# Vision-and-text block: both weighting halves of a unit in one quarter

## The edit

Quarter 1 of a unit now holds the weighting matmuls of both query halves, one behind the other; quarter 2 holds none. The waits inside `weigh`, the fills and the programs of the other engines are as before.

```diff
                     if prep and unit + 1 == UNITS:
                         scores(i + 1, 0, j, 1 - parity)
-                    if att and j in (1, 2):
-                        weigh(i, unit, parity, j - 1)
+                    if att and j == 1:
+                        weigh(i, unit, parity, 0)
+                        weigh(i, unit, parity, 1)
                     if q in FILLS:
```

## The computation

```python
h = tok(x)                                   # patch embedding, class token, positions
h = concatenate([h, txt], axis=1)            # (32, 807, 192)

def attn(x):                                 # of layernorm(h)
    q, k, v = split(x @ qkv_w.T + qkv_b)     # 12 heads of 16
    a = softmax(einsum("bhnd,bhmd->bhnm", q, k) * 16 ** -0.5)
    o = einsum("bhnm,bhmd->bhnd", a, v)
    return o.reshape(B, N, C) @ proj_w.T + proj_b

h = h + attn(layernorm(h))
h = h + soft_moe(layernorm(h))               # slots, gelu, experts, combine
```

## Where the time went without the edit

| | |
|---|---|
| time, median of 3 runs | 4133.36 us (4129.53 to 4142.29) |
| span of the profiled execution | 4141.0 us |
| TensorE matmul (PE) | 3957.9 us busy, 96% |
| TensorE weight load (PEld) | 2144.0 us, 52% |
| ScalarE (ACT) | 2512.1 us, 61% |
| VectorE (DVE) | 1871.2 us, 45% |
| GpSimd (POOL) | 494.8 us, 12% |
| chain that ended last | PE 94%, issue 2%, ACT 2%, DVE 1% |
| PE waits before scores (L484) | issue 74.3 us in 32 times, ACT probs 15.2 us in 31 times |

### Its profile

How to read it: one execution, slowest core, us unless ns; L and a number is a source line. 1 busy time by engine, 2 the same in 40 slices (tenths; PEclk the granted TensorE clock), 3 DMA queues, 4 the chain that set the end, 5 groups by cost and what they waited for, 6 DMA issues and landing times.

```text
span 4141.0 us, 78186 instructions
## 1 busy us (share of the span) xinstructions
PE 3957.9 (96%) x25984; PEld 2144.0 (52%) x25984; DVE 1871.2 (45%) x5500; ACT 2512.1 (61%) x3297; POOL 494.8 (12%) x357
## 2 busy tenths in 40 slices
PE   5999999999999999999999999999999999999996
PEld 3455555555554555555555545555545555545543
DVE  3354444444444444445444444544444444444433
ACT  0666666665666665666656566656566655666672
POOL 1111011111011110111110111110111101111100
PEclk6999999999999999999999999999999999999996
DMA  3322323232323232322223232323232223232220
GB/s 81 63 65 59 63 58 67 56 70 54 68 51 74 56 70 54 69 50 68 62 55 63 54 70 56 73 52 67 52 73 56 67 57 67 52 72 58 50 44 13
DMA packets 153753, 249.45 MB, mean 60 GB/s; under 512 B 24891, under 2 KB 127593, under 8 KB 153205
## 3 DMA queue, kind: packets, MB, share of 16 engines
q1 hardware_dynamic: 153204, 242.51, 27.9%
HBM read 163.01 MB, written 80.65 MB: 59 GB/s over the span
## 4 chain that ended last, share of the span: by engine, by line
PE 94%; issue 2%; ACT 2%; DVE 1%; SPq 0%; DMA 0%; POOL 0%; POOLq 0%; DVEq 0%; ACTq 0%
PE ps_o L500 27%; PE ps_s L484 27%; PE ps_a L380 8%; PE ps_a L399 7%; PE ps_c L425 4%; PE ps_a L383 4%; PE ps_a L413 3%; PE ps_c L438 2%; PE ps_c L471 2%; PE ps_c L458 2%; PE ps_c L432 2%; PE ps_a L392 1%; ACT probs L574 1%; PE ps_c L448 1%; PE ps_c L442 1%
## 5 line engine op out<-in xcount | busy, mean ns | idle before, releaser
L574 ACT ACTIVATE probs<-ps_s 115x808 f32<-115x808 f32 (+1 forms) x2688 | 2202.2, 842 | 1303.8 <-PE ps_s L484 1300.6
L484 PE MATMUL ps_s<-Qs,Ks 98*115 98x404 bf16 (+1 forms) x5376 | 1400.9, 356 | 93.5 <-issue 74.3
L500 PE MATMUL ps_o<-probs,v 115*17 115x404 f32 (+1 forms) x10752 | 1231.2, 528 | 0.9 <-ACT probs L574 0.9
L484 PEld LDWEIGHTS ps_s<-Qs,Ks 98*115 98x115 bf16 (+1 forms) x5376 | 606.5, 135 | 900.6 <-issue 551.5
L500 PEld LDWEIGHTS ps_o<-probs,v 115*17 115x17 f32 (+1 forms) x10752 | 181.4, 96 | 433.2 <-issue 413.2
L380 PE MATMUL ps_a<-w_conv_sb,xa_sb 128*108 128x192 f32 (+1 forms) x1792 | 360.4, 347 | 26.8 <-DVE h L697 18.4
L380 PEld LDWEIGHTS ps_a<-w_conv_sb,xa_sb 128*108 128x108 f32 (+1 forms) x1792 | 305.0, 181 | 104.0 <-DVE h L697 62.3
L399 PE MATMUL ps_a<-xnT,w_qk_sb 96*128 96x404 f32 x768 | 314.0, 532 | 4.5 <-ACT f L591 3.5
L1035 POOL TENSOR_TENSOR parts<-r,const 128x808 bf16<-128x808 f32 x96 | 168.6, 1756 | 1180.2 <-DVE r L715 1180.2
L711 DVE CAST parts<-f 128x404 bf16<-128x404 f32 x192 | 99.6, 519 | 428.8 <-ACT f L591 428.8
L1024 POOL TENSOR_TENSOR ve<-mv,const 117x7 f32<-117x7 f32 x32 | 6.7, 208 | 2104.2 <-DVE mv L767 2104.2
(11 more groups left out here) (119 smaller groups left out, 3405.4 us busy)
## 6 DMA issues: line engine op xcount, KB each, us to landing
scr_parts<-parts SPq DMA_DIRECT2D x96, 606.0 KB, 3.0
Qs<-scr_parts SPq DMA_DIRECT2D x576, 101.0 KB, 3.8
Ks<-scr_parts SPq DMA_DIRECT2D x576, 101.0 KB, 4.9
xa_sb<-in_x SPq DMA_DIRECT2D x32, 756.0 KB, 4.8
out<-y SPq DMA_DIRECT2D x32, 486.0 KB
xb_sb<-in_x SPq DMA_DIRECT2D x64, 189.0 KB, 5.1
out<-y SPq DMA_DIRECT2D x32, 60.8 KB
scr_shift<-in_no_shift SPq DMA_DIRECT2D x32, 37.9 KB, 2.2
```

Source lines behind the costliest of these rows:

```text
L484: last = mm(ps_s[0:rows(tile), n % 2, hf, 0:HF], Ks[:, (half + g) % 2, j, TS * tile:TS * tile + rows(tile)], Qs[:, (half + g) % 2, j, hf * ...
L500: last = mm(ps_o[32 * j:32 * j + HD + 1, hf, 0:HF], v[0:m, half, tile, 4 * g + j], probs[0:m, (half + unit) % 2, j, hf * HF:hf * HF + HF], ...
L574: nc.scalar.activation(probs[0:m, (half + unit) % 2, j].rearrange("p (a n) -> p a n", a=2), ps_s[0:m, n % 2, :, 0:HF], ACT.Exp).then_inc(s ...
```

## Timing with the edit

Change in run time: +1.0%.

The changed kernel took 4174.1 us (median of 4 runs, 4169.44 to 4191.0) against 4131.44 us (4128.07 to 4142.29) for the kernel before: ratio 1.0101, 95% interval 1.0066 to 1.0136. It is slower, by about 43 us or 1.3 us per image; the forecast was 4110 us. The two profiled executions lie closer together, 4141.0 and 4170.4 us, because the profiled one of before was the slowest of its four.

What follows compares the result with a forecast made beforehand. The prediction took TensorE, busy 96% of the span, to bound the kernel. Saving 175 us and giving back 150 us in waits left about 25 us net, so 4110 us, range 4055 to 4195.

Steps and rivals of the forecast that it cites:

- one scores/weighting alternation per unit: In each of 672 units, joining the weighting halves and the score pairs saves 0.13 + 0.13 us, 175 us in all.
- some 4.2 us per image: Loss from scores waiting for exponentials where quarters lack fills, plus about six more places with one short fill.
- three named places: Quarter pairs 18/19, 54/55 and 74/75 without fills, where scores would wait, about 0.7 to 0.8 us.
- stand closer behind the drains: Fills 10 and 22 come closer behind the drains of 9 and 21, costing about 0.5 us per image.
- 25 us of gain: Whole kernel: net gain expected from 175 us saved less 150 us of new waits.
- small difference of two large terms: The net result, about 25 us faster, set between 175 us saved and 150 us given back.

## Afterwards

### Why the prediction was wrong

**The main cause.** Putting both weighting halves of a unit into one quarter (a merge) saves TensorE time, and the waits that it uncovers are larger. An image has 84 quarters, each from one score pair to the next; around the turn of the image (quarters 79 to 3) both kernels are disturbed by instruction issue. Inside the image, in quarters 4 to 78 and where the clock was at its full 2.4 GHz, 19 merges saved 4.12 us and the quarters that grew by a wait lost 5.56: 3.70 where scores wait for an exponential, 1.86 where a fill (a piece of another stage's work on TensorE) waits for the drain of an earlier one, the copy of its result out of the buffer. The lowered clock cost another 1.0 us there in the profiled execution. With the merge made only in the nine units where nothing waits, the kernel took 4048.92 us, ratio 0.9815; made only in the other twelve it took 4303.73 us, ratio 1.0439.

**The saving of one scores/weighting alternation per unit, 0.26 us, was right in kind and a little too large.** The forecast took 0.13 us for the seam between two weighting halves and 0.13 us for the score pair. The chain shows 1.48 us for 16 instructions instead of 2 x 0.80, and 0.83 us for four score instructions instead of 2 x 0.48. Over all quarters a merge saved less: 0.22 us, and 0.23 in the kernel that merged only where nothing waits, from 0.15 to 0.32 us by unit. For 21 units that is 4.6 us per image instead of 5.5, some 28 us less in all. The Trainium skill, "TensorE: Matmul & The Clock Gate", section "Step-by-step: what each phase is for", says that the drain of one matmul overlaps the fill of the next in a stream (it means the array's, not the fills of this kernel). The trace agrees within the weighting, where the second half adds 0.68 us to the 0.80 of the first; that each change between scores and weighting costs 0.12 to 0.13 us is what this kernel's rows show beside it.

**The "some 4.2 us per image" of waits for exponentials held.** Inside the image they were 3.70 us, with 0.70 us at each of the three named places (quarters 19, 55, 75), as forecast. The mechanism was tested directly: with exponentials over 32 of 404 queries per half (0.22 us in place of 0.84), the change saved 2.06 us per image inside the image at full clock, where with full exponentials it cost 1.44. As a whole it then came out about 10 us ahead, 4042.78 against 4052.37 us. One ScalarE row shows the mechanism: 3.12 us idle, then three exponentials in a row for 2.43 us.

**The step that failed is the term for fills that "stand closer behind the drains", about 0.5 us per image: it is 1.86 us.** This is the largest miss of the sum, 1.4 us per image or 44 us. With the smaller saving (28 us), less the 16 us by which the waits for exponentials came out smaller, it turns the forecast's 25 us of gain into a loss of some 30 us at full clock. The forecast named the fills of quarters 10 and 22, which cost 0.41 and 0.45 us. It missed quarter 47, where the second xt fill waits 0.42 us for VectorE's copy of the first, and quarter 36, where the q/k fill waits for a chain on VectorE. The second is seen in the chain of waits of the changed kernel (start, length, piece):

```profile
2036.10 1.48 PE ps_o L500 x16
2037.58 0.42 PE ps_c L442 x3
2038.00 0.02 issue
2038.02 0.52 DVE lT L868
2038.54 0.02 issue
2038.56 0.99 DVE nmax L903
...
2039.70 0.53 DVE xnT L704
2040.23 0.04 issue
2040.27 1.62 PE ps_a L399 x4
```

VectorE drains the last lT fill, computes the maximum over tokens and only then drains the last xnT fill. The weighting half of quarter 34, 0.80 us, had covered most of that: in the kernel before, the same fill starts 0.02 us behind the scores.

```profile
2017.02 0.01 issue
2017.04 1.62 PE ps_a L399 x4
```

**The clock was left out of the forecast, the second step that failed.** It cost 1.0 us per image inside the image in the profiled execution. In the kernel before, the granted clock fell only around the turn of the image. In the changed one it also falls behind the xt fills (quarters 46 and 47, unit 11). Timeline of TensorE, changed kernel, then two rows of the view by windows (window, its length, busy time of each engine, PEclk, DMA share, GB/s):

```profile
2057.95 1.64 PE L458 MATMUL ps_c<-disp,x 115*96 115x32 f32 x14 [0.42 <-DVE xt L877]
2059.41 1.58 PE L484 MATMUL ps_s<-Qs,Ks 98*117 98x404 bf16 x4
2060.92 2.90 PE L500 MATMUL ps_o<-probs,v 115*17 115x404 f32 x16
...
2055.00:2060.00 5.00, 4.58 (x36) 3.67 (x36) 1.62 (x5) 2.17 (x3) 2.05 (x2) 0.89 0.01 3
2060.00:2076.00 16.00, 16.00 (x59) 6.81 (x57) 3.83 (x11) 6.01 (x8) 2.25 (x2) 0.50 0.10 39
```

The same stretch of the kernel before, in the same view:

```profile
2032.00:2037.00 5.00, 5.00 (x46) 3.28 (x43) 1.72 (x5) 2.21 (x4) 2.37 (x2) 1.00 0.00 0
2037.00:2053.00 16.00, 16.00 (x110) 8.65 (x110) 9.73 (x37) 12.26 (x17) 4.15 (x3) 1.00 0.20 79
```

Before, TensorE is busy without a gap through both xt fills and keeps 1.00, which is 2.4 GHz. After, it is idle for 0.42 us between them and goes to 0.50, 1.2 GHz: the weighting of a unit takes 2.90 us instead of 1.55 and 59 instructions run where 110 did. The gap is there in every image, the fall in 9 of 28; each of the nine began 0.75 to 1.60 us behind the gap. Eight profiles point the same way: 9, 16 and 19 falls in units 11 and 12 where unit 11 was merged, 0 to 5 where it was not. With the two halves of unit 11 alone put back the kernel took 4136.77 us, ratio 1.0001 (0.998 to 1.0023) against 1.0101 for the full change, and the wait itself explains only 7 of those 40 us (give or take 17). The Trainium skill, same page, section "A second HAM failure mode: psum-queue depth-cycling", tells of another kernel, in which frequent short idles between groups of matmuls made the clock go back and forth. The idle here is short too, but not frequent: in the 12 us before each of the nine falls it is the only gap over 0.15 us. Why one such gap is enough in some images and not in others no run here shows.

**Net.** By the measured terms, -4.6 us of saving for 21 units, 3.7 and 1.9 us of waits and 1.0 us of clock inside the image make +2.0 us per image, 64 us; measured were 43 us. The difference lies around the turn of the image, where both kernels pause for instruction issue and the clock falls in many images of both: 17.65 us before and 15.95 after in the profiled pair. How much of that is the change and how much the chance of one profiled execution isn't settled; the profiled one of before was the slowest of its four. Over all runs the mean granted clock of the changed kernel was not lower than that of before (0.952 to 0.958 in four runs, 0.945 to 0.957 in the 20 listed of before), so what the clock took inside the image seems to have moved there from the turn and not to have been added. The cost at full clock alone, 1.44 us or 46 us in 32 images, is near what was measured, though it leaves the turn out. The forecast called its result a small difference of two large terms. Its range allowed for a smaller saving and not for more waits, and ended at 4195 us, above what was measured; its likeliest value had the sign wrong.

**What stays open.** With short exponentials and a merge in 17 units, those without a drain wait, the kernel saves 3.12 us per image inside the image at full clock. It gained some 66 us and not 100 against the kernel before with short exponentials. In its profile the turn of the image took 1.41 us more, with the clock lowered 8.2 us per image against 4.7, and the mean granted clock of its four runs was 0.948 to 0.955 against 0.962 to 0.967. Clock took part of the saving back in both kernels with short exponentials and a merge, but not in the one with full exponentials and nine merges (0.953 to 0.959 against 0.947 to 0.957); what sets it at the turn was not isolated.

### What to carry to other kernels

Two independent halves of one engine's work, done apart, can be worth more than the time saved by joining them, when the second covers the time in which another engine makes what this one needs next: here the second weighting half hid a 0.84 us exponential in some places and a drain in four others, for the price of 0.22 us. So batch work only where each slot that it leaves is covered by other work, and find those slots one by one. In this kernel, with two score buffers, the quarters that grew by 0.40 us or more for an exponential (19, 35, 51, 55, 59, 75) all lie where two quarters in a row held no fill or one fill shorter than the exponential. The same edit in nine of 21 units took 1.85% off the time, in all 21 it added 1.0%.

### What was not expected of the hardware

A gap of 0.42 us before a fill of 32-column matmuls was followed, in 9 of 28 images, by a stretch at 1.2 GHz, the longest over 16 us, in a place where the kernel before never left 2.4 GHz; in the same trace no fall began behind the gaps of 0.59 us at quarters 19 and 55. And mean busy share misled: TensorE's fell from 96% to 92% and its work from 3957.9 to 3826.8 us, while the kernel became slower. Part of that fall was the granted clock, 0.948 in the one profile and 0.958 in the other.
